# Transfers of an attention and feed-forward kernel: value bias ahead of the query tiles, loads of the fourth tile spread, orders laid out anew

### What is the reference?

```python
def layernorm(x): return (x - mean(x)) / sqrt(var(x) + 1e-5)

def attention(x):            # B=4, T=4096, C=1024, 16 heads of 64
    q, k, v = heads(x @ Wq + bq), heads(x @ Wk + bk), heads(x @ Wv + bv)
    att = q @ k.T / 8
    # key s is seen by query t if s <= t and s % 4 != 3
    att = softmax(where(mask == 0, -inf, att))
    return merge(att @ v) @ Wp + bp

def ffn(x):                  # one of 8 matrices, chosen by logits + Gumbel noise of u
    idx = argmax(log_softmax(logits) - log(-log(u)))
    return x @ W[idx] + b[idx]

x = x + layernorm(attention(layernorm(x)))
x = x + layernorm(ffn(layernorm(x)))
```

### What does the change do?

The value bias's load is placed before the loads of the query tiles, behind the second weight block. The projection's bias goes ahead of the first four residual tiles, and these wait for the exponentials 5, 11, 17 and 23 of the fourth tile; the loads of the feed-forward weights begin 8 exponentials sooner, and the feed-forward bias waits for the 31st exponential of the tile. In the scheduler a transfer now also occupies one shared pipe (MOVES, microseconds each) and lands a delay later (LANDS, other values), the biases are jobs of it with readers, and PACE, IDLE and URGENT have other values, so the orders of all five engines come out differently. The semaphore of one small store is split in two. No arithmetic is changed.

```diff
@@ -217,12 +217,14 @@
             "bound": 0.8, "cmax": 0.16, "croot": 0.55, "negc": 0.2, "ycopy": 0.61, "ycopyb": 0.5, "zrow": 0.5, "zinv": 0.15,
             "zout": 0.35, "zback": 0.5, "ynorm": 0.61, "zadd": 0.6, "zstat": 1.51, "zroot": 0.9, "x1": 1.27, "xstat": 1.51,
             "x1root": 0.9, "ln3": 0.74, "turn": 1.25, "fadd": 0.6, "fstat": 1.51, "froot": 0.9, "final": 1.34,
-            "finish": 0.68, "store": 0.4, "resid": 0.4, "ones": 0.2, "load": 0.6, "wp": 1.0, "wf": 1.0, "bcol": 0.9,
+            "finish": 0.68, "store": 0.4, "resid": 0.4, "ones": 0.2, "load": 0.6, "wp": 1.0, "wf": 1.0, "bf": 1.0, "biases": 0.5, "bcol": 0.9,
             "biasrow": 2.0, "brow": 3.0}[kind]
 
 
-LANDS = {"token": 10.6, "feature": 3.0, "zrow": 3.6, "zout": 1.5, "zback": 6.1, "turn": 4.0, "store": 2.1,
-         "resid": 5.9, "bcol": 3.6}
+LANDS = {"token": 2.6, "feature": 0.8, "zrow": 1.8, "zout": 1.7, "zback": 2.3, "turn": 1.2, "store": 0.4,
+         "resid": 1.4, "bcol": 3.3, "biases": 1.2, "wp": 0.5, "wf": 0.4, "bf": 0.4}
+MOVES = {"token": 2.4, "feature": 1.4, "zrow": 0.15, "zout": 0.15, "zback": 1.4, "turn": 1.4, "store": 1.7,
+         "resid": 2.4, "biases": 2.4, "wp": 2.4, "wf": 2.5, "bf": 2.5}
 LAG = {"pe": 0.37, "dve": 0.3, "act": 0.26, "pool": 0.17, "sp": 0.2}
 
 
@@ -243,7 +245,7 @@
     jobs = {}
 
     def job(engine, kind, key, *after):
-        jobs[kind, key] = (engine, job_us(kind, key), LANDS.get(kind, LAG.get(engine, 0.0)) if engine == "sp" else LAG.get(engine, 0.0),
+        jobs[kind, key] = (engine, job_us(kind, key), LANDS.get(kind, LAG.get(engine, 0.0)) if engine != "pe" else LAG["pe"],
                            [a for a in after if a is not None])
 
     def fed(what, n):
@@ -331,7 +333,7 @@
                 job("dve", "negc", v[1:], ("croot", v[1:]))
             elif v[0] == "O":
                 s = v[1]
-                job("dve", "zadd", v[1:], ("made", v), ("x1", s - 1) if s else None)
+                job("dve", "zadd", v[1:], ("made", v), ("x1", s - 1) if s else None, None if s else ("biases", 0))
                 if v[2]:
                     job("dve", "zstat", s, ("zadd", v[1:]))
                     job("pool", "zroot", s, ("zstat", s))
@@ -342,7 +344,7 @@
                     job("sp", "turn", s, ("ln3", s), ("made", ("F", s - 2, 1)) if s >= 2 else None)
             elif v[0] == "F":
                 s = v[1]
-                job("dve", "fadd", v[1:], ("made", v), ("final", s - 1) if s else None)
+                job("dve", "fadd", v[1:], ("made", v), ("final", s - 1) if s else None, None if s else ("bf", 0))
                 if v[2]:
                     job("dve", "fstat", s, ("fadd", v[1:]))
                     job("pool", "froot", s, ("fstat", s))
@@ -356,13 +358,15 @@
         job("pool", "wp", c, ("made", ("Q", 3, 7)), ("exp", 2 * BASE[2] + 24 + 9 * c))
     first = 2 * BASE[3]
     for c in range(8):
-        job("pool", "wf", c, ("made", ("K", 7, 7)), ("exp", first - 24 + 5 * c))
-    job("sp", "bcol", 0, ("made", ("O", 3, 1)))
+        job("pool", "wf", c, ("made", ("K", 7, 7)), ("exp", first - 32 + 5 * c))
+    job("sp", "bcol", 0, ("made", ("O", 3, 1)), ("bf", 0))
     job("pool", "biasrow", 0, ("made", ("O", 3, 1)))
     job("pool", "biasrow", 1, ("bcol", 0), ("biasrow", 0))
     job("sp", "brow", 0, ("biasrow", 1))
+    job("sp", "biases", 0, ("made", ("V", 7, 2, 1)))
     for s in range(4):
-        job("sp", "resid", s, ("made", ("V", 7, 2, 1)))
+        job("sp", "resid", s, ("biases", 0), ("exp", first + 4 + 6 * s))
+    job("pool", "bf", 0, ("made", ("V", 7, 2, 1)), ("exp", first + 30))
     job("dve", "ones", 0, ("apply", 39))
 
     attention = []
@@ -414,15 +418,15 @@
     return jobs, lead, fills, attention
 
 
-URGENT = {"ycopy": 1.7, "evict": 2.6, "exp": 0.5, "mask": 11.5, "bound": 4.2, "cmax": 2.8, "croot": 8.8,
-          "negc": -9.4, "zrow": -2.3, "zinv": -0.4, "zout": 19.1, "zback": 10.5, "rstd": -0.2, "final": 1.1,
-          "fadd": -8.0, "store": -0.7, "zstat": -4.2, "x1": -3.9, "resid": 11.7, "stats": -0.8, "weights": 9.5,
-          "turn": 2.5, "x1root": -11.6, "ln3": -4.2, "finish": -3.7, "zroot": -13.1, "zadd": 4.2, "xstat": 7.1,
-          "ones": -13.2, "square": 0.0, "feature": 4.2, "fstat": 3.9, "apply": 3.1, "ynorm": -1.7, "froot": -2.7,
-          "norm": 1.2, "token": 1.8, "load": -1.2, "brow": -5.7, "wf": -2.4, "bcol": 2.0, "biasrow": 7.3,
-          "ycopyb": 0.5, "wp": -0.3}
-PACE = [0.713, 1.104, 0.774, 1.003]
-IDLE = [-0.01, 0.05, 0.01, 0.03]
+URGENT = {"ycopy": 3.6, "evict": 2.8, "exp": 0.2, "mask": 12.7, "bound": 5.9, "cmax": 3.0, "croot": 5.2,
+          "negc": -9.1, "zrow": -5.4, "zinv": -0.4, "zout": 17.2, "zback": 9.9, "rstd": 0.5, "final": 2.6,
+          "fadd": -4.7, "store": 2.1, "zstat": -4.1, "x1": -6.3, "resid": 10.4, "stats": -1.7, "weights": 9.5,
+          "turn": 7.4, "x1root": -9.4, "ln3": -6.7, "finish": -4.4, "zroot": -12.4, "zadd": 7.1, "xstat": 5.1,
+          "ones": -14.6, "square": 2.2, "feature": 2.0, "fstat": 0.7, "apply": 3.3, "ynorm": 0.6, "froot": -1.9,
+          "norm": 2.5, "token": 1.8, "load": -1.9, "brow": -2.8, "wf": 0.3, "bcol": -2.2, "biasrow": 7.8,
+          "ycopyb": 0.5, "wp": -6.9, "bf": -6.0, "biases": -2.0}
+PACE = [0.644, 1.111, 0.827, 1.02]
+IDLE = [-0.09, 0.1, 0.05, 0.01]
 SWITCH = 0.1
 
 
@@ -434,7 +438,7 @@
     free = {e: 0.0 for e in ("pe", "dve", "act", "pool", "sp")}
     queue = {e: [] for e in free}
     open_ = {e: {} for e in free}
-    left, follow = {}, {}
+    left, follow, ended, pipe = {}, {}, {}, 0.0
     streams = [list(attention), lead + [x for f in fills for x in f]]
     at = [0, 0]
     size = [len(f) for f in fills]
@@ -448,8 +452,8 @@
     def settle(k):
 
         engine, _, _, after = jobs[k]
-        x = max([landed[a] - (jobs[a][2] if a[0] == k[0] and a[0] not in ("unit", "pv") and a in jobs else 0.2 if
-                              a in jobs and jobs[a][0] == engine == "dve" else 0.0) for a in after], default=0.0)
+        x = max([ended[a] if a[0] == k[0] and a[0] not in ("unit", "pv") and a in ended else landed[a] - (
+            0.2 if a in jobs and jobs[a][0] == engine == "dve" else 0.0) for a in after], default=0.0)
         if engine is None:
             land(k, x)
         else:
@@ -510,7 +514,12 @@
         del open_[e][k]
         queue[e].append((x, *k))
         free[e] = x + us
-        land(k, x + us + lag)
+        ended[k] = x + us
+        if k[0] in MOVES:
+            pipe = max(pipe, x + us) + MOVES[k[0]]
+            land(k, pipe + lag)
+        else:
+            land(k, x + us + lag)
         if e == "pe":
             at[which] += 1
     return queue, landed
@@ -529,7 +538,7 @@
     for i in range(10):
         sp.append((-399.0 + i, "token", i))
     sp.append((-393.5, "consts", 1))
-    sp.append((-389.5, "consts", 2))
+    sp.append((-393.2, "consts", 2))
     dve.append((-400.0, "fixed", 0))
     act.append((-400.0, "warm", 0))
     act.append((LOADED[9] + 5.0, "gumbel", 0))
@@ -550,8 +559,6 @@
         sp.append((at + last_at[j] + 1.2, "tailstore", s))
     pool.append((-400.0, "load", 0))
     pool.append((-399.0, "load", 1))
-    pool.append((landed["made", ("V", 7, 2, 1)] + 0.5, "bf", 0))
-    sp.append((landed["made", ("V", 7, 2, 1)] + 0.5, "biases", 0))
     return [sorted(q, key=lambda item: item[0]) for q in (pe, dve, act, pool, sp)]
 
 
@@ -764,7 +771,7 @@
     s_ycopyb = sem("s_ycopyb")
     s_zrow = [sem(f"s_zrow{i}") for i in range(2)]
     s_zinv = sem("s_zinv")
-    s_zout = sem("s_zout")
+    s_zout = [sem(f"s_zout{i}") for i in range(2)]
     s_zback = sem("s_zback")
     s_ynorm = sem("s_ynorm")
     s_res = [sem(f"s_res{i}") for i in range(4)]
@@ -1534,9 +1541,9 @@
             elif kind == "zout":
                 A.wait_ge(s_zinv, key + 1)
                 A.dma_start(out=zscr_d[key].rearrange("(p f) -> p f", p=128),
-                            in_=zi[:, key % 2, :]).then_inc(s_zout, 16)
+                            in_=zi[:, key % 2, :]).then_inc(s_zout[key % 2], 16)
             elif kind == "zback":
-                A.wait_ge(s_zout, 16 * (key + 1))
+                A.wait_ge(s_zout[key % 2], 16 * (key // 2 + 1))
                 A.wait_ge(s_ynorm, 2 * key)
                 A.dma_start(out=zb[:], in_=zscr_d[key].partition_broadcast(64)).then_inc(s_zback, 16)
             elif kind == "tailzroot":
@@ -1645,12 +1652,13 @@
             elif kind == "wf":
                 G.wait_ge(s_sel, 8)
                 G.wait_ge(s_unit, UNIT_N["K", 7, 7])
-                G.wait_ge(s_exp, 2 * BASE[3] - 23 + 5 * key)
+                G.wait_ge(s_exp, 2 * BASE[3] - 31 + 5 * key)
                 G.indirect_dma_start(out=wfb[:, key, :], out_offset=None, in_=wf_d,
                                      in_offset=IndirectOffsetOnAxis(gcol[:, key:key + 1], 0)
                                      ).then_inc(s_wf[key], 16)
             else:
                 G.wait_ge(s_unit, UNIT_N["V", 7, 2, 1])
```

(9 more changed lines are left out.)

### Where does the old version spend its time?

How to read it: one execution, slowest core, us unless ns; L and a number is a source line. 1 busy time by engine, 2 the same in 40 slices (tenths; PEclk the granted TensorE clock), 3 DMA queues, 4 the chain that set the end, 5 groups by cost and what they waited for, 6 DMA issues and landing times.

```text
span 735.0 us, 17657 instructions; the slowest of 8 cores (725.6 to 735.0 us)
## 1 busy us (share of the span) xinstructions
PE 653.9 (89%) x5678; PEld 356.2 (48%) x5691; DVE 416.8 (57%) x744; ACT 517.3 (70%) x600; POOL 194.2 (26%) x367
## 2 busy tenths in 40 slices
PE   1697889999879989999999999799999999999955
PEld 1353334454445555555655655355555555555422
DVE  4353655758757544533333333375766867677496
ACT  3333255334569888779998998698899898899246
POOL 1101232324524331111222213433531331331200
PEclk9998999999999999999999999999999999999978
DMA  8999265775657240220212213832233232222314
GB/s 201 140 217 186 71 131 145 173 144 130 109 139 150 75 97 16 46 44 7 55 31 44 45 31 55 219 63 71 62 99 90 72 101 87 88 88 88 130 30 143
DMA packets 82470, 71.91 MB, mean 98 GB/s; under 512 B 61776, under 2 KB 68176, under 8 KB 82384
## 3 DMA queue, kind: packets, MB, share of 16 engines
q1 hardware_dynamic: 73088, 59.38, 31.7%
q0 software_dynamic: 8928, 11.14, 10.3%
q10 hardware_dynamic: 368, 0.27, 0.1%
HBM read 60.66 MB, written 8.52 MB: 94 GB/s over the span
## 4 chain that ended last, share of the span: by engine, by line
PE 61%; ACT 13%; DVE 7%; issue 7%; DMA 7%; POOL 4%; ACTq 0%; DVEq 0%; SPq 0%; POOLq 0%
PE pj L893 19%; PE yab L1019 16%; ACT Pr L1451 11%; PE pj L938 11%; PE sps L961 6%; DMA wkb<-wk 3%; PE yab L938 3%; POOL Pr L1598 2%; DMA bpb<-bp 2%; PE sps L963 2%; DMA zr<-yev 1%; PE sps L1070 1%; DVE lnst L1099 1%; PE sps L1031 1%; DVE lnst L1100 1%
## 5 line engine op out<-in xcount | busy, mean ns | idle before, releaser
L1451 ACT ACTIVATE Pr<-sps,negc 128x1024 bf16<-128x1024 f32 (+1 forms) x416 | 428.9, 1081 | 90.3 <-PE sps L963 86.5
L1019 PE MATMUL yab<-Pr,Vsb 64*65 64x512 bf16 (+3 forms) x1900 | 266.4, 344 | 14.3 <-POOL Pr L1598 7.3
L1019 PEld LDWEIGHTS yab<-Pr,Vsb 64*65 64x65 bf16 x1900 | 117.3, 107 | 105.3 <-issue 56.9
L961 PE MATMUL sps<-QY,Ksb 64*128 64x512 bf16 (+2 forms) x480 | 153.3, 341 | 2.8 <-ACT Pr L1451 1.6
L963 PE MATMUL sps<-QY,Ksb 64*128 64x512 bf16 (+2 forms) x480 | 153.8, 342 | 0.0
L1598 POOL TENSOR_TENSOR Pr<-Pr,mk_sb 128x172 bf16<-128x172 bf16 x192 | 102.3, 551 | 146.1 <-ACT Pr L1451 144.6
L961 PEld LDWEIGHTS sps<-QY,Ksb 64*128 64x128 bf16 x480 | 44.4, 94 | 43.3 <-issue 17.4
L893 PE MATMUL pj<-wpb,QY 64*128 64x512 bf16 x384 | 58.5, 382 | 4.4 <-DVE zf L1235 3.5
L1125 DVE TENSOR_TENSOR Vsb<-pj,bvb 128x512 bf16<-128x512 f32 x44 | 29.1, 685 | 44.1 <-PE pj L893 36.4
L1223 DVE TENSOR_TENSOR QY<-yev,zb 64x512 bf16<-64x512 f32 x64 | 44.8, 700 | 14.5 <-DMA zb<-zscr 13.4
L963 PEld LDWEIGHTS sps<-QY,Ksb 64*128 64x128 bf16 x480 | 44.4, 94 | 1.7
(11 more groups left out here) (190 smaller groups left out, 885.4 us busy)
## 6 DMA issues: line engine op xcount, KB each, us to landing
xin<-xkv SPq DMA_DIRECT2D x21, 512.0 KB, 4.5
xr<-xq SPq DMA_DIRECT2D x16, 512.0 KB, 3.3
zb<-zscr SPq DMA_DIRECT2D x31, 256.0 KB
xin<-xq SPq DMA_DIRECT2D x12, 512.0 KB, 5.7
out<-xr SPq DMA_DIRECT2D x12, 512.0 KB, 2.7
wkb<-wk POOLq DMA_DIRECT2D x4, 512.0 KB, 11.9
wvb<-wv POOLq DMA_DIRECT2D x4, 512.0 KB, 7.8
wqb<-wq POOLq DMA_DIRECT2D x4, 512.0 KB, 14.9
```

Source lines behind the costliest of these rows:

```text
L961: PE.matmul(sps[s % 2][:, 0, off:off + w], Ksb[0:64, g, hp, kc:kc + 128], QY[0:64, t, hp, n0:n0 + w], start=True, stop=True, tile_position ...
L1019: mm = PE.matmul(yab[0:65, 512 * hd + n0:512 * hd + n0 + w], Vsb[64 * row:64 * row + 64, c, 65 * h:65 * h + 65], Pr[64 * row:64 * row + 64 ...
L1451: A.activation(out=Pr[:, s % 4, :, 0:wide], in_=sps[s % 2][:, :, 0:wide], func=AF.Exp, bias=negc[:, k:k + 1], scale=0.125).then_inc(s_exp, 1)
```

### What were the times without the change?

| what | value |
|---|---|
| time, median of 3 runs | 739.63 us (737.73 to 740.94) |
| profiled execution | 736.16 us; span of its slowest core 735.0 us |
| TensorE busy | 653.9 us, 89% |
| ScalarE busy | 517.3 us, 70% |
| VectorE busy | 416.8 us, 57% |
| share of TensorE in the chain that ended last | 61% |
| granted TensorE clock, mean of the slowest core | 0.978 |
| value bias: asked for at, to landing | 36.9 us, 16.0 us |
| projection bias: asked for at, to landing | 461.0 us, 12.3 us |

### What was expected?

TensorE was taken to bound the kernel around the fourth tile's start. 739.6 - 4.5 gave about 735 us, and a small share for better-timed transfers elsewhere gave 734.5 us, range 726 to 744.

### What happened to the run time?

Change in run time: -1.3%.

The changed kernel takes 729.13 us (median of 4 runs, 726.94 to 749.84) against 738.68 us; the ratio is 0.9866, with a 95% interval of 0.9819 to 0.9912, so 1.34% or 9.9 us of 738.7. The run of 749.84 us had one die at a lower clock and is left out of the ratio. The profiled execution took 726.94 us.

A forecast was written before the change was run, and what follows sets the result against it.

The forecast's parts named there:

- the fourth tile's transfers: Start of the fourth tile: asking for the projection's bias first and spreading the other loads saves 4.5 us.
- everything else: Transfers outside the fourth tile's start: a small share for better timing, taking about 735 us to 734.5.
- the orders laid out anew: Printed orders of all engines, with other paces: some microseconds either way, no sign given.
- The projection's bias: Fourth tile's start: its first reader on VectorE waits 7.9 us; landing before the projection is done returns four to five us.
- the 5.8 us: TensorE's extra idle time in the stretch with the bias wait against the stretch before: 48.56 - 42.80 us busy.
- The spacing of the residual tiles: Fourth tile: four residual tiles spaced by six exponentials each, with no cost counted.
- Nothing else in that stretch holds TensorE for long: Fourth tile's start: the reason given for four to five of 5.8 us coming back once the bias lands early.
- The value bias: Asked for at 36.9 us, first read at 53.0; its reader waits, but moving it counts zero, plus or minus two us.

### Why the total fell in the forecast's range, and its parts did not

The forecast was 734.5 us, in a range of 726 to 744; 729.13 were measured. The direction was right, and the gain about twice what was forecast (9.9 us for 5.1). The sum behind it gave 4.5 us to the fourth tile's transfers and about 0.5 to everything else; by the medians the measured 9.9 us are shared the other way. That the total still fell in the range is owed to the width of the range, 18 us, and not to the sum.

**The main cause of the measured outcome is the orders laid out anew.** With the value bias and the fourth tile's loads both put back where they were, and only the new orders left (with the small store's split semaphore), the kernel still took 0.9916 of the time before (0.9879 to 0.9952), 6.2 us less against 9.9 with everything. What the two placements add to it is not resolved: the interval of the whole change, 0.9819 to 0.9912, overlaps this one, and with the fourth tile's loads alone put back the ratio was 0.9839 (0.9757 to 0.9921). No profiled execution with the old orders shows that gain in the first three tiles: there the fourth tile starts at 457 to 462 us (median of the cores), with the new orders at 452 to 455. TensorE's waits for others from 60 to 450 us are 23.8 to 26.2 us (mean of the cores) in the seven kernels with old orders, 19.1 us with the new orders alone and 16.4 in the changed kernel; 24.5 - 19.1 = 5.4 us of waits are gone there with the orders alone. The prediction saw that the orders change, had no sign for them and counted them as nothing. That is the step that failed.

**The projection's bias: sized 4.5 us, worth about 3 by the medians.** VectorE waited for this bias at the start of the fourth tile. The forecast took the 5.8 us by which TensorE was idler there than in the stretch before and expected four to five back. TensorE's own wait behind the bias's reader was shorter, 3.9 us on the core it read and 3.2 on the mean of the cores. With the bias alone asked for first, in the old orders, the kernel took 0.9958 of the time (0.9914 to 1.0003), 3.1 us, and the fourth tile with the tail was 2.8 us shorter in the profiled execution. With the new orders, the changed loads shorten that part by 2.7 to 3.7 us in the profiled executions (from 270.6 and 271.6 to 267.9), but the ratio with these loads put back, 0.9839, shows no such loss. So the term is about a third too big by the medians; the interval holds 4.5 us as well as nothing. The new orders alone, with the bias in its old place, already cut VectorE's wait for it from a mean of 7.2 us to 1.4, though the fourth tile and the tail got no shorter by it (271.6 us, 271.4 before).

**The spacing of the residual tiles was counted as harmless and isn't.** "Nothing else in that stretch holds TensorE for long" was read from a trace in which the residual tiles landed while the bias was waited for. With all the fourth tile's loads as changed but the old orders, the kernel was slower, 1.0037 (1.0007 to 1.0067): the bias's mean wait of 7.2 us was gone, VectorE waited 10.7 us for the spaced residual tiles, and TensorE's wait behind VectorE's additions rose from 3.2 to 5.5 us. With the bias asked for first and the residual tiles not spaced, VectorE waited for none of them. (The feed-forward weights' loads were moved along with the spacing; their share is not separated.) In the changed kernel the same spacing costs VectorE 4.1 us and TensorE at most 0.8. So in the old orders the changed loads lose, and in the new ones their worth is not resolved; the trace of one set of orders does not price them in the other.

**The value bias: zero, as forecast.** Moved by itself ahead of the query tiles it gave 1.0004 (0.9971 to 1.0036). Its first reader had started within 0.1 us of its landing in the trace, which looked like a wait, but VectorE had been busy until then. The forecast said that this reader did wait for it; the price of nothing was right, that clause wasn't. Whether the move helps within the new orders is open: the fourth tile starts at 452.1 and 453.7 us with it and at 455.1 without, where the seven kernels with old orders spread by 4.7 us.

**Where in the orders the gain sits.** With the new orders alone TensorE's waits fall from 8.7 to 6.7 us between 60 and 120 us, from 5.1 to 2.2 between 200 and 250, and from 8.3 to 7.0 between 250 and 450; between 120 and 200 they rise by 0.7. Single places copied into the old orders, one by one, didn't bring it. Taking the last query tile sooner cut its wait from 3.6 to 0.5 us, but the kernel took 0.9978 of the time (0.9945 to 1.0012), not clear of no change: TensorE's waits from 60 to 500 us only fell from 29.9 to 29.1 us, in part because it then waited for the next tile's transposes. Five more moves of that kind gave 1.0011 (0.9976 to 1.0047). Those moves, the projection's bias first and the softmax sums ahead of two token loads together gave 0.9926 (0.9896 to 0.9957), 5.5 us, which is not to be told from the new orders alone; about 3 of them are the bias's, and TensorE's waits from 200 to 250 us stayed at 5.4 us against 5.1 in the profiled execution. Some 2 us may be such places' gain, or the measurement's spread; the rest of what the new orders bring was found in no place that was tried. That the new scheduler does better because its transfers share one stream would fit, but was not shown: its times, priorities and paces were changed together, and no run separates them. So the orders as a whole are shown to be the cause; which part of them is open.

### What carries over to other kernels?

In a kernel whose engines all follow printed orders, a wait at one place is a price only until the next engine's queue is looked at: taking it away moved the loss, in whole or in part, in three of four places here (to the residual tiles, to the transposes, to a key eviction). So when a change lays the orders out anew, don't book it as noise around the named edits: add up the bound engine's waits for others over the whole span (here some 30 us between 60 and 500 us, of which the new orders alone took 6.9) and give the new orders a share of that. And before spacing a group of transfers, find the first reader of each, since the wait that hides them now goes with the edit.

### What did the runs show of the hardware?

A transfer of 4 KB, the softmax sums, takes a median of 2.0 us to land in the kernel before (its slowest core, 31 issues, least 1.9) and took 8.0 us once (4.4 to 8.0 us at that place on the six cores with a record), when it was asked for 1.1 us behind a token load of 512 KB and 2.3 us behind another, with a 256 KB load between them. The Trainium skill, "DMA: Bandwidth & Descriptors", section "Queues, rings and completion order", says that each DMA engine takes a ring's descriptors in order; the late landing agrees with that. So does what followed when the sums went ahead of the two token loads: the next 4 KB, of the inverted sums, now stood behind them and took 6.5 to 7.1 us to land on four cores, where the kernel before had 2.3 to 3.9 on seven; the sums ahead of them took 2.0 to 4.4 us on six.

The granted clock of TensorE fell to 0.77 to 0.89 (mean of 15 us, between its levels of 1.2 and 2.4 GHz) on all eight cores from 60 to 75 us, behind the wait of 3.2 to 3.7 us for the last query tile, and stayed at 1.00 there in the changed kernel, where that wait was 0.9 to 1.0 us. From 90 to 105 us it was 0.86 to 1.00 before and 0.77 to 0.89 in the changed kernel, so the changed kernel is not spared such a stretch. Seven full matmuls behind that wait took 3.19 us on one core of the kernel before and 1.67 us in the changed kernel.
